# A fused graph and expert kernel: first gathers moved into the routing block, slot table and late W2 work reordered

### Which function is being tuned?

```python
x = x + _L0_gnn_ref(_layernorm(x), adj, W, b)       # A @ (LN(x) @ W + b) / deg, A is 4096 x 4096
x = x + _L0_ffn_ref(_layernorm(x)[None], ...)[0]    # 8 experts, top 2 of each of 4096 tokens:
    # gate_scores = softmax(xt @ Wg + bg); the two best, their scores made to sum to 1
    # h = gelu(xt @ W1[e] + b1[e]); expert_out = h @ W2[e] + b2[e]; sum of both, weighted
x = x + _L1_gnn_ref(_layernorm(x), adj, W, b)       # relu((A+I normalised) @ x @ W.T + b)
x = x + _L1_ffn_ref(_layernorm(x)[None])[0]         # elementwise on 256 columns
```

### What does the change do?

The two gathers of the first slot are issued by GpSimd at the end of the routing block, after the waits for all stores that they read from. An additional gather, of 128 rows of `x` into `warm_row` which nobody reads, is issued ahead of them. VectorE computes the slots' table after the tokens, where it stood in the loop over batches before, and signals `tokens_ready` between the two. In the expert block VectorE takes the first slot's rows before it splits late units, splits two of them then, and the other two after the first slot's hidden values. GpSimd reads the number of slot pairs after the second slot's gathers.

```diff
@@ -134,8 +134,10 @@
     gates = keep("gates", [P, BLOCKS], F32)
     shift1 = gates[:, 0:NT]
     table = keep("table", [P, 64], I32)
-    xn = keep("xn", [P, 2, D], F32)
+    warm_row = keep("warm_row", [P, D], F32)
+    keep("first_room", [P, 16], I32)
     WORK_AT = keep.at
+    keep.at -= 64
 
     x_sb = Region(X_AT, end)("x_sb", [P, NT, D], F32)
     experts = Region(W_AT, end)("experts", [P, UNITS, 2, 1024], F16)
@@ -301,6 +303,18 @@
     def over_experts(ap):
         return ap.unsqueeze(2).broadcast_to([P, NT, E])
 
+    AHEAD = 4
+    w = Region(WORK_AT, LATE_AT)
+    rows = [w(f"rows{i}", [P, SR, ROW], F32) for i in range(2)]
+    rows_end = w.at
+    first_tokens = keep("first_tokens", [P, AHEAD * SR], I32)
+
+    def gather(pool, i, indices, at):
+        for r in range(SR):
+            pool.indirect_dma_start(rows[i][:, r, :], None, ln_rows[:, :],
+                                    bass.IndirectOffsetOnAxis(ap=indices[:, at + r:at + r + 1], axis=0)
+                                    ).then_inc(sem(f"rows_loaded{i}"), 16)
+
     XT_FROM, XT_EACH, ROWS_OUT_AT, ROWS_OUT_LAST = 20, 3, 4, 20
     PIECES = ((0, 2), (2, 6), (8, 8), (16, 8), (24, 8))
 
@@ -450,8 +464,18 @@
                 low_row(n)
             for u in range(W2_UNIT0 + 6, LATE_UNIT0):
                 split_middle(u)
+            pool.indirect_dma_start(warm_row[:, :], None, x[:, :], bass.IndirectOffsetOnAxis(ap=spare_i[:, 0:1], axis=0)
+                                    ).then_inc(sem("warmed"), 16)
             for k in range(2):
                 pool.wait_ge(sem(f"early_stored{k}"), 16 * (NT // 8))
+            pool.wait_ge(sem("late_stored"), 16 * 2)
+            pool.wait_ge(sem("x1_stored"), 16 * NG)
+            pool.wait_ge(sem("mix_stored"), 16)
+            pool.wait_ge(sem("tokens_ready"), 1)
+            pool.tensor_copy(first_tokens[:, :], tokens[:, 0:AHEAD * SR]).then_inc(sem("token_ready"), 1)
+            pool.wait_ge(sem("token_ready"), 1)
+            gather(pool, 0, first_tokens, 0)
+            pool.wait_ge(sem("warmed"), 16)
 
         @block.vector
         def _(v):
@@ -764,16 +788,6 @@
                     st.link(v.tensor_tensor(score, chosen16[1][:, :, :], over_experts(share[2]), ALU.mult))
                     st.wait()
                     v.tensor_tensor(mix[:, :, :], score, mix[:, :, :], ALU.add).then_inc(sem("mix_ready"), 1)
-                if q == BATCHES // 2 - 2:
-                    st.link(v.tensor_copy(slots_f, slots_i[:, :]))
-                    st.link(v.tensor_tensor(past, slots_f.unsqueeze(2).broadcast_to([P, 2 * MAX_PAIRS, E]),
-                                            end_at[:, :].unsqueeze(1).broadcast_to([P, 2 * MAX_PAIRS, E]), ALU.is_ge))
-                    st.link(v.tensor_reduce(slots_f, past, AX, ALU.add))
-                    st.did(v.tensor_scalar(table[:, 0:2 * MAX_PAIRS], slots_f, float(E - 1), None, ALU.min))
-                    st.link(v.tensor_scalar(table[:, MORE_PAIRS:MORE_PAIRS + 1], end_at[:, E - 1:E], -1.0, None, ALU.add))
-                    st.link(v.tensor_single_scalar(table[:, MORE_PAIRS:MORE_PAIRS + 1], table[:, MORE_PAIRS:MORE_PAIRS + 1],
-                                                   SLOT.bit_length(), ALU.arith_shift_right))
-
             v.wait_ge(sem("inverse_used"), 2 * NT)
             found = pb[2][:, 0:BLOCKS]
             st.did(v.tensor_scalar(lack_ps, found, 0.0, -1.0, ALU.is_gt, ALU.mult))
@@ -781,7 +795,17 @@
             st.link(v.tensor_tensor(lack, lack_ps, lack, ALU.add))
             st.did(v.scalar_tensor_tensor(out=tokens[:, 0:BLOCKS], in0=found, scalar=float(T // 2), in1=lack,
                                           op0=ALU.add, op1=ALU.add))
-            st.link(v.tensor_scalar(tokens[:, BLOCKS:BLOCKS + 4 * SR], spare[:, 0:1].broadcast_to([P, 4 * SR]), float(T // 2), None, ALU.add))
+            st.did(v.tensor_scalar(tokens[:, BLOCKS:BLOCKS + 4 * SR], spare[:, 0:1].broadcast_to([P, 4 * SR]), float(T // 2), None, ALU.add))
+            st.wait()
+            v.sem_inc(sem("tokens_ready"), 1)
+            st.link(v.tensor_copy(slots_f, slots_i[:, :]))
+            st.link(v.tensor_tensor(past, slots_f.unsqueeze(2).broadcast_to([P, 2 * MAX_PAIRS, E]),
+                                    end_at[:, :].unsqueeze(1).broadcast_to([P, 2 * MAX_PAIRS, E]), ALU.is_ge))
+            st.link(v.tensor_reduce(slots_f, past, AX, ALU.add))
+            st.did(v.tensor_scalar(table[:, 0:2 * MAX_PAIRS], slots_f, float(E - 1), None, ALU.min))
+            st.link(v.tensor_scalar(table[:, MORE_PAIRS:MORE_PAIRS + 1], end_at[:, E - 1:E], -1.0, None, ALU.add))
+            st.link(v.tensor_single_scalar(table[:, MORE_PAIRS:MORE_PAIRS + 1], table[:, MORE_PAIRS:MORE_PAIRS + 1],
+                                           SLOT.bit_length(), ALU.arith_shift_right))
 
         @block.scalar
         def _(a):
@@ -1024,7 +1048,7 @@
                           ).then_inc(sem("inverse_used"), 1)
 
     w = Region(WORK_AT, LATE_AT)
-    rows = [w(f"rows{i}", [P, SR, ROW], F32) for i in range(2)]
+    w.at = rows_end
     row_gates = [rows[i][:, :, D:ROW] for i in range(2)]
     warm = w("warm", [P, G], F32)
     rT = [w(f"rT{i}", [P, 2, DC, SLOT], F16) for i in range(2)]
@@ -1032,8 +1056,6 @@
     act_h = [w(f"act_h{i}", [P, 2, FC, SLOT], F16) for i in range(2)]
     y = [w(f"y{i}", [P, SR, D], F32) for i in range(2)]
     FQ = FC // 2
-    AHEAD = 4
-    first_tokens = w("first_tokens", [P, AHEAD * SR], I32)
     token = [w(f"token{i}", [P, (AHEAD + 1) * SR], I32) for i in range(2)]
     y_f = w("y_f", [P, SR, D], F32)
     b2_all = w("b2_all", [P, E, D], F32)
@@ -1052,13 +1074,6 @@
         @block.gpsimd
         def _(pool):
             pool.sem_inc(sem("y_free"), 2)
-            more = pool.value_load(table[0:1, MORE_PAIRS:MORE_PAIRS + 1], min_val=T // SLOT - 1, max_val=MAX_PAIRS - 1)
-
-            def gather(i, indices, at):
-                for r in range(SR):
-                    pool.indirect_dma_start(rows[i][:, r, :], None, ln_rows[:, :],
-                                            bass.IndirectOffsetOnAxis(ap=indices[:, at + r:at + r + 1], axis=0)
-                                            ).then_inc(sem(f"rows_loaded{i}"), 16)
 
             def add_rows(i, r):
                 pool.indirect_dma_start(x_rows[:, :], bass.IndirectOffsetOnAxis(ap=token[i][:, r:r + 1], axis=0),
@@ -1077,15 +1092,13 @@
                 pool.sem_inc(sem("waited"), 1)
 
             assert SR == 2 and AHEAD == 4
-            pool.tensor_copy(first_tokens[:, :], tokens[:, 0:AHEAD * SR]).then_inc(sem("token_ready"), 1)
-            pool.wait_ge(sem("token_ready"), 1)
-            gather(0, first_tokens, 0)
-            gather(1, first_tokens, SR)
+            gather(pool, 1, first_tokens, SR)
+            more = pool.value_load(table[0:1, MORE_PAIRS:MORE_PAIRS + 1], min_val=T // SLOT - 1, max_val=MAX_PAIRS - 1)
             for i in range(2):
                 pool.wait_ge(sem(f"rows_loaded{i}"), 16 * SR)
                 pool.wait_ge(sem("rT_ps_ready"), i + 1 + 1)
                 pool.wait_ge(sem("gates_taken"), i + 1)
-                gather(i, first_tokens, (2 + i) * SR)
+                gather(pool, i, first_tokens, (2 + i) * SR)
             take_tokens(0, 0)
             with pool.Fori(0, more) as pr:
                 for k in range(2):
@@ -1095,7 +1108,7 @@
                     pool.wait_ge(sem("rT_ps_ready"), s + 2 + 1 + 1)
                     pool.wait_ge(sem("gates_taken"), s + 2 + 1)
                     pool.sem_inc(sem("waited"), 1)
-                    gather(k, token[k], AHEAD * SR)
+                    gather(pool, k, token[k], AHEAD * SR)
                     landed_until(s, 0)
                     add_rows(k, 1)
                     pool.wait_ge(sem(f"rows_loaded{1 - k}"), (pr + (k + 2)) * (16 * SR))
@@ -1255,12 +1268,14 @@
                                     ).then_inc(sem("y_scaled"), 1)
 
             v.sem_inc(sem("w2_parts"), LATE_UNIT0 - W2_UNIT0)
-            for k in range(UNITS - LATE_UNIT0):
+            next_rows(0, 0)
+            for k in range(2):
                 split_late(k)
-            next_rows(0, 0)
             split_hidden(0, 0, range(0, 1))
             next_rows(1, 1)
             split_hidden(0, 0, range(1, FQ))
+            for k in range(2, UNITS - LATE_UNIT0):
+                split_late(k)
             v.wait_ge(sem("b2_loaded"), 16)
             with v.Fori(0, more) as pr:
                 for k in range(2):
```

### What does the profiler show before the change?

One profiled execution on the slowest core, in us unless ns is written; L12 is line 12 of the kernel. 1 busy time (PEld: TensorE's weight loads), 2 busy tenths in 40 slices (PEclk: granted clock), 3 DMA queues, 4 the chain that ended last, 5 costly groups with the idle time before them and its releaser, 6 DMA issues. The chain is left out here.

```text
span 1075.2 us, 22179 instructions
## 1 busy us (share of the span) xinstructions
PE 956.4 (89%) x6724; PEld 627.4 (58%) x6725; DVE 559.4 (52%) x1643; ACT 404.4 (38%) x826; POOL 360.0 (33%) x416
## 2 busy tenths in 40 slices
PE   4988999999922799999999999999819999999993
PEld 1444544444411689898989898898704454444541
DVE  6734113127598566565656565665436334161754
ACT  4863758676787233232323232323112101010111
POOL 3510000014575345454545455454425320110110
PEclk9999999999965799999999999999959999999997
DMA  9785898899786423232332323232259978876771
GB/s 346 307 293 186 287 328 319 312 345 371 257 278 183 156 41 55 45 54 45 50 50 45 54 43 56 40 55 44 46 161 393 406 254 298 291 240 189 231 254 35
DMA packets 91265, 200.00 MB, mean 186 GB/s; under 512 B 13328, under 2 KB 47120, under 8 KB 91088
## 3 DMA queue, kind: packets, MB, share of 16 engines
q1 hardware_dynamic: 69248, 164.17, 43.5%
q0 software_dynamic: 17792, 31.02, 14.6%
q10 hardware_dynamic: 4176, 4.19, 1.2%
HBM read 176.41 MB, written 22.94 MB: 185 GB/s over the span
## 5 line engine op out<-in xcount | busy, mean ns | idle before, releaser
L921 PE MATMUL bank<-adj_f,feat 128*128 128x512 f16 x1024 | 240.8, 390 | 17.4 <-DMA adj_f<-in_adjT 15.7
L1202 ACT ACTIVATE act_f<-bank,b_sb 128x256 f32<-128x256 f32 x304 | 127.6, 471 | 288.4 <-PE bank L1148 288.4
L1148 PE MATMUL bank<-rT,experts 128*128 128x256 f16 x1824 | 207.8, 275 | 0.9 <-DVE rT L1215 0.9
L1169 PE MATMUL bank<-experts,act_h 128*128 x1824 | 205.3, 273 | 1.4 <-DVE y_f L1247 1.4
L1148 PEld LDWEIGHTS bank<-rT,experts 128*128 x1824 | 179.5, 98 | 22.9 <-issue 1.2
L1169 PEld LDWEIGHTS bank<-experts,act_h 128*128 128x128 f16 x1824 | 176.8, 98 | 21.6 <-issue 1.7
L1064 POOL DMA_INDIRECT x_rows<-y,token x76 | 121.9, 1604 | 193.1 <-DVE y L1254 165.2
L921 PEld LDWEIGHTS bank<-adj_f,feat 128*128 128x128 f16 x1024 | 97.5, 96 | 144.4 <-issue 18.1
L1588 PE MATMUL bank<-adj_g,feat 128*128 128x512 f16 x768 | 179.7, 387 | 0.3 <-POOL feat L1393 0.3
L805 ACT ACTIVATE spent<-adj_f 128x1024 f16<-128x1024 f32 x128 | 135.1, 1055 | 33.5 <-DMA adj_f<-in_adjT 28.3
L1588 PEld LDWEIGHTS bank<-adj_g,feat 128*128 128x128 f16 x768 | 73.8, 96 | 94.1 <-issue 0.8
(11 more groups left out here) (258 smaller groups left out, 910.0 us busy)
## 6 DMA issues: line engine op xcount, KB each, us to landing
adj_f<-in_adjT SPq DMA_DIRECT2D x128, 512.0 KB, 6.7
adj_g<-in_adjT SPq DMA_DIRECT2D x72, 512.0 KB, 6.0
adj_early<-in_adjT SPq DMA_DIRECT2D x24, 512.0 KB, 6.6
adj_g<-in_adjT SPq DMA_DIRECT2D x48, 256.0 KB, 3.1
unit_f<-in_W SPq DMA_DIRECT2D x16, 512.0 KB, 7.3
stage<-in_W SPq DMA_DIRECT2D x12, 512.0 KB, 7.0
x_ring<-in_x POOLq DMA_DIRECT2D x16, 256.0 KB, 7.6
x_rows<-agg SPq DMA_DIRECT2D x4, 1024.0 KB, 9.6
```

Source lines behind the costliest of these rows:

```text
L921: last = pe.matmul(mine(s)[ib * DC + c][:, :], feat0[:, j, h, c * P:(c + 1) * P], adj_0[j % RING][:, ib * HALF_SWEEP:(ib + 1) * HALF_SWEEP ...
L1148: last = pe.matmul(pb[2 + q][:, k * SLOT:(k + 1) * SLOT], w1_part(e * DC + (f // FQ * W2_UNIT0 + c), wh)[:, (f % FQ) * P:(f % FQ + 1) * P] ...
L1169: last = pe.matmul(pb[6 + r][:, 0:D], act_h[i][:, ah, f, r * P:(r + 1) * P], experts[:, ds(e * DC + (W2_UNIT0 + f // UH), 1), wh, (f % UH) ...
L1202: last = a.activation(act_f[q][:, k, :], pb[2 + q][:, k * SLOT:(k + 1) * SLOT], ACT.Gelu, bias=b1_sb[:, ds(e * FC + (2 * q + k), 1)], scal ...
```

### What were the times without the change?

| | us |
|---|---|
| median of 3 runs (lowest, highest) | 1076.81 (1073.89, 1079.71) |
| the profiled execution, its own time | 1077.18 |
| its span in the trace | 1075.2 |
| TensorE busy in the span | 956.4 (89%) |
| TensorE's granted clock from 345.5 to 362.0 us, as a share of full speed | 0.50 |
| same, from 362.0 to 372.0 us | 0.93 |

### What was expected?

TensorE idles 10.3 us until the first slot's rows land, then bounds itself. Its start moves from 355.94 to 351.2 to 353.1, gaining 2.8 to 4.7 us, taken as 4.2: 1072.6 us, range 1068.5 to 1077.0.

### Did it help?

New time over old: 0.9972, so close to no change.

| | us |
|---|---|
| before, median of 14 runs (lowest, highest) | 1077.45 (1073.89, 1080.37) |
| after, median of 14 runs (lowest, highest) | 1074.6 (1072.74, 1077.65) |
| ratio after / before, 95% interval | 0.9972 [0.996, 0.9983] |
| the profiled execution after, its own time; its span | 1072.74; 1070.7 |

The gain is 0.28% of 1077.45, or 3.0 us, between 1.8 and 4.3 by the interval. Both profiled executions are single ones from spreads of 6.5 us (before) and 4.9 us (after), so the 4.5 us between their spans are not the gain.

A forecast was written before the change was run, and what follows sets the result against it.

The forecast's parts named there:

- The kernel's end moves with the start of the first transposes: Expert block's start: TensorE idles 10.3 us until the first slot's rows land, then bounds its own stretch; transposes at 355.94 us.
- The old routing block ends with ScalarE, not with the tokens: Routing block's end before: ScalarE's four W2 multiplications end it at 348.07 us, not VectorE's tokens at 346.80.
- The spare gather, "at most as long as a slow one": Routing block's end: the spare gather holds GpSimd until about 346.4 us, by when the tokens are there.
- forecast's better case: First slot's gathers both take 0.96 us; chain takes about 2.9 us, ends at 349.3, rows land near 351.2.
- "The block now ends with GpSimd, at 349.5 to 351.3": Routing block's end after: GpSimd is last, with the chain of copy and gathers ending at 349.3 or 351.2 us.
- A gain between 2.8 and 4.7 us: Start of the first transposes: 355.94 less 351.2 to 353.1 us; 4.2 us was taken.
- forecast's worse case: First slot's gathers stay at 1.89 us; chain ends at 351.2 and the rows land at 353.1.
- TensorE ready 1.3 us behind the block's end, hardly behind the rows: Expert block's start: TensorE must load a value first, ready about 1.3 us after the block's end, about when rows land.
- Moving VectorE's late units only avoids a new wait: Expert block, VectorE: late units took 4.63 us, done at 354.34, ahead of the rows; moving them only avoids a new wait.
- The two units behind the first slot fit into VectorE's slack: Expert block: the two late units now behind the first slot, 2.3 us, should fit into VectorE's slack.
- the slower outcome that the forecast named as possible: Two late units before the second slot's activations stall the transition beyond the gain; gathers gain nothing: about 1079 us.
- The clock rises as long after the first layer's start as before: Expert block: TensorE's clock should rise as long after the first layer's start as before the change.

### Why was the prediction right in its range, and where a step failed?

The main cause: TensorE is idle until it can transpose the first slot's rows and start the first layer, and the stretch behind that is its own, so the kernel gains about what that start gains. The transposes are 3.16 us earlier, counted from the start of ScalarE's late W2 multiplications (8.60 for 11.76 us), and so is the first layer (10.54 for 13.70). The time fell by 3.0 us (1.8 to 4.3): 1074.6 us against the 1072.6 forecast, in the range of 1068.5 to 1077.0 and within the half per cent that was held likeliest.

Two parts of the change make this up, and they depend on each other. VectorE's new order alone, done to the old kernel, started the first layer 1.72 us earlier (11.98; its time, 0.999 [0.9975, 1.0005] of the old one, can't be told from it). With that order, issuing the gathers before the barrier, with the tokens ahead of the table, gives another 1.44 us. The gathers' move with VectorE's old order had the transposes as early as the full change (8.63), but the first layer 0.42 us later than before (14.12).

- **The kernel's end moves with the start of the first transposes: right.** To the changed kernel, adding 2.0 us of GpSimd work, or 1.75 us to the tokens' way, moved the transposes by 1.68 and 1.75 us, and took the time from 0.9972 of the old one to 0.9984 [0.997, 0.9999] and 0.9982 [0.9968, 0.9996]. The intervals overlap, so it is the traces that carry this. And where VectorE holds back the first layer, as with its old order, the layer counts and not the transposes.
- **The old routing block ends with ScalarE, not with the tokens: right.** GpSimd's drain, at 346.4, and the tokens, at 346.80, were both done before ScalarE's 348.07.
- **The spare gather, "at most as long as a slow one": right, but it was not what made the real ones short.** It took 1.06 us. The forecast's better case had the spare one leave the others at 0.96, and they took 1.00 and 0.96. But without it they took 1.06 and 0.98, and the time was 0.9965 [0.995, 0.998] of the old one. The kernel before had them at 1.82 and 1.89 because VectorE's late units ran beside them: with only those moved away they took 1.06 and 0.98. The Trainium skill, GPSIMD Engine Reference, Specifications, says that GpSimd's SBUF interfaces are shared with VectorE, with contention from VectorE instructions that have two SBUF inputs. Each late unit has two, and these traces agree, though not gather by gather: in one of them a gather beside a late unit took 0.95 us and the next one 1.96.
- **"The block now ends with GpSimd, at 349.5 to 351.3": the step that failed.** It put the block's end 0.2 us behind the second gather. It came 3.35 us behind it, since GpSimd's drain stands between, which ends 3.1 us behind the gather. That drain was in the trace of the kernel before, where it ended 2.3 us behind GpSimd's last operation, hidden under ScalarE. The forecast started the transposes with the rows' landing, 1.88 us behind the gather; they started 350.89 - 346.30 = 4.59 us behind it. That is 2.7 us of the possible gain. In part this was made up, as GpSimd's copy of the tokens, with which its chain begins, started 1.19 us behind the start of ScalarE's late multiplications, where the forecast had 2.2. So the 4.7 us of the forecast's better case, with short gathers, became 3.16.
- **A gain between 2.8 and 4.7 us: right, in part by luck.** The measured start lies near the forecast's worse case, 8.60 us behind the start of ScalarE's late multiplications where that case has 8.9. But that case had long gathers and no drain. The short gathers took 2.0 us off it and the earlier copy 1.0, and the drain put 2.7 on.
- **TensorE ready 1.3 us behind the block's end, hardly behind the rows: the first half right, the second wrong.** It was 350.89 - 349.65 = 1.24 us, with "issue" as what ended the wait. But the last of the gathers' data had moved by 348, so TensorE started 2.9 us or more behind the rows.
- **Moving VectorE's late units only avoids a new wait: wrong in the "only".** Taking them away from beside the gathers also made the gathers shorter, as said above. The new wait is real too. With the gathers moved but the late units left ahead of the rows, the first layer started 3.58 us later than in the changed kernel, and the time was 1.0013 [1.0002, 1.0025] of the old one.
- **The two units behind the first slot fit into VectorE's slack: right as far as the traces tell.** From the first layer's start to the second layer's it is 14.27 us in the changed kernel and 14.29 in the one with all units ahead of the rows, at the same granted clock. So the slower outcome that the forecast named as possible, 1079 us, did not come.
- **The clock rises as long after the first layer's start as before: nearly.** The granted clock is 0.50 of full speed (1.2 GHz) at the first layer's start, and rises to 1.00 (2.4 GHz) 5.4 us behind it before and 6.0 us behind it after; TensorE had been at the layer's matmuls since its start. But in eight profiles this lies anywhere between 2.7 and 6.0 us, in no order that follows the change. The stretch from the first layer's start to the second layer's follows it: 12.84 us where the clock rose after 2.7, 14.02 before, 14.27 after, 14.29 where it rose after 6.0. This alone scatters a single run by over a us.

### What carries over to other kernels?

Before work is moved up to a barrier, look in the trace at the drains of the engines there: an engine whose drain hides behind another's work shows its full length once it comes last, and rows that have landed help nobody until the barrier opens. Look also at what the neighbour engine does beside a slow instruction before paying for a warm-up: here the order on VectorE alone started the first layer 1.72 us earlier, and the warm-up gave nothing that can be measured. The gathers' move is worth something only with the other parts: without VectorE's new order it lost time, and without the earlier tokens it brought no earlier start than that order alone. And follow a chain to the work that counts: early transposes with a late first layer are no gain.

### What was not expected of the hardware?

- GpSimd's drain at the end of the routing block ended 3.1 us behind its last work where that was a gather, 2.8 us where subtractions came behind the gathers, and 2.3 us in the kernel before. ScalarE's drain ended with its work.
- The same drain at the end of the expert block took 2.44 us in the two kernels that gather the first slot behind the barrier and 5.04 to 5.05 in the six that gather it ahead, with the same work just before it. Refilling its program to about the old length didn't shorten it. The reason is open.
- A gather of 128 normalised rows took 0.95 to 1.17 us elsewhere, but for one of 1.53 in two profiles, and 1.16 to 1.96 beside VectorE's late units, but for one of 0.95. With the late units ahead of the rows in the changed kernel, one that began 0.6 us behind their start took 1.43.
- The granted clock rose from 0.50 to 1.00 of full speed between 2.7 and 6.0 us behind the first layer's start in eight profiles of nearly the same program. What sets this, no run here shows.
